# Row means spread by DMA, centring into PSUM, and a new fill and drain in a two-layer graph kernel

**Profile.** One profiled execution on the slowest core, in us unless ns is written; L12 is line 12 of the kernel. 1 busy time (PEld: TensorE's weight loads), 2 busy tenths in 40 slices (PEclk: granted clock), 3 DMA queues, 4 the chain that ended last, 5 costly groups with the idle time before them and its releaser, 6 DMA issues.

```text
span 509.2 us, 11261 instructions
## 1 busy us (share of the span) xinstructions
PE 487.3 (96%) x3304; PEld 447.1 (88%) x3304; DVE 414.4 (81%) x1350; ACT 388.0 (76%) x972; POOL 274.3 (54%) x464
## 2 busy tenths in 40 slices
PE   3799999999999999999999999999999999999975
PEld 3578999999999999999999999999999999999974
DVE  3677899888889988888998888899888889988753
ACT  2578887777888777788877778887777888777753
POOL 2176545656655565665556566555656655565541
PEclk9999999999999999999999999999999999999999
DMA  8012222211222212122221112222211222210001
GB/s 271 28 53 64 83 84 82 62 63 40 82 82 82 82 62 60 43 82 82 82 82 62 62 41 82 82 82 82 62 60 43 82 82 82 82 62 21 23 22 42
DMA packets 36619, 35.80 MB, mean 70 GB/s; under 512 B 2432, under 2 KB 35968, under 8 KB 36608
## 3 DMA queue, kind: packets, MB, share of 16 engines
q1 hardware_dynamic: 36608, 35.66, 22.1%
HBM read 27.27 MB, written 8.39 MB: 70 GB/s over the span
## 4 chain that ended last, share of the span: by engine, by line
PE 92%; ACT 3%; DVE 2%; issue 1%; DMA 1%; POOL 0%; SPq 0%; POOLq 0%; DVEq 0%; ACTq 0%
PE bank L613 85%; PE bank L704 5%; PE bank L667 1%; DMA WabT_raw<-WabT 1%; ACT gT_hi L347 0%; ACT W2g L319 0%; ACT squares L412 0%; DVE zT L485 0%; ACT uT_hi L351 0%; ACT beta_bc L320 0%; ACT h L398 0%; ACT Wab_hi L311 0%; DVE x L525 0%; DVE h_lo L446 0%; ACT Q L338 0%
## 5 line engine op out<-in xcount | busy, mean ns | idle before, releaser
L613 PE MATMUL bank<-W_hi,gT_hi 128*128 128x256 f32 x256 | 72.4, 283 | 2.3 <-DVE A_lo L471 1.4
L446 DVE TENSOR_TENSOR uT_lo<-bank,uT_hi 128x512 fp32r<-128x512 f32 x32 | 22.1, 691 | 62.3 <-ACT uT_hi L351 62.3
L613 PE MATMUL bank<-W_hi,gT_lo 128*128 128x256 f32 x256 | 72.3, 282 | 0.0
L613 PE MATMUL bank<-W_lo,gT_hi 128*128 128x256 f32 x256 | 72.1, 282 | 0.0
L260 POOL TENSOR_TENSOR ve<-mv,eps_ln 128x2 f32<-128x2 f32 x32 | 6.2, 195 | 111.4 <-DVE mv L541 111.4
L613 PE MATMUL bank<-Wab_hi,hT_hi 128*128 128x512 f32 x128 | 53.8, 420 | 7.9 <-DVE hT_lo L477 7.9
L372 ACT ACTIVATE g<-g 128x512 f32<-128x512 f32 x64 | 40.5, 633 | 22.4 <-DVE g L464 21.6
L613 PE MATMUL bank<-W_hi,uT_hi 128*128 128x512 f32 x128 | 50.9, 398 | 1.4 <-DVE uT_lo L446 1.4
L613 PEld LDWEIGHTS bank<-W_hi,gT_hi 128*128 128x128 f32 x256 | 48.7, 190 | 3.9 <-DVE A_lo L471 1.6
L613 PE MATMUL bank<-Wab_hi,hT_lo 128*128 128x512 f32 x128 | 50.9, 398 | 0.0
L613 PE MATMUL bank<-W_hi,uT_lo 128*128 128x512 f32 x128 | 50.7, 396 | 0.0
(11 more groups left out here) (111 smaller groups left out, 1823.6 us busy)
## 6 DMA issues: line engine op xcount, KB each, us to landing
x_s<-x SPq DMA_DIRECT2D x32, 256.0 KB, 2.8
xT_s<-xT SPq DMA_DIRECT2D x32, 256.0 KB, 3.0
adjT_s<-adjT SPq DMA_DIRECT2D x32, 256.0 KB, 3.7
out<-y SPq DMA_DIRECT2D x32, 256.0 KB, 2.1
WabT_raw<-WabT SPq DMA_DIRECT2D x1, 512.0 KB, 5.5
W1T_raw<-W1T SPq DMA_DIRECT2D x1, 512.0 KB, 7.2
W2T_raw<-W2T SPq DMA_DIRECT2D x1, 512.0 KB, 8.2
b_bc<-b SPq DMA_DIRECT2D x1, 256.0 KB, 6.2
```

The lines of the kernel that those rows point to most:

```text
L446: dve.tensor_tensor(out_, whole, hi.bitcast(F32), ALU.subtract).then_inc(lo_ready, 1)
L613: i = pe.matmul(out_[:, 0:rhs.shape[-1]], lhsT, rhs, start=n == 0, stop=n == len(pairs) - 1)
```

**Timings so far.**

| What | Value |
|---|---|
| Time, median of 3 (lowest, highest) | 513.08 us (510.74, 513.67) |
| The profiled execution's own time | 510.99 us |
| Its span, first to last instruction | 509.2 us |
| Mean granted TensorE clock | 0.997 |
| Busy: TensorE, VectorE, ScalarE, GpSimd | 487.3, 414.4, 388.0, 274.3 us |
| Chain that ended last: share of TensorE | 92% |

**Task.**

```python
h = relu(layernorm(x))
x = x + relu(concat([h, (adj @ h) / max(deg, eps)]) @ W.T)      # deg: row sums of adj
h = relu(layernorm(x))
H = (adj != 0); w = adj[0]; Dn = 1 / (H @ w); Be = 1 / H.sum(0) # 0 where the sum is 0
conv(u, W, b) = Dn * (H @ (Be * (H.T @ (u @ W.T)))) + b
g = layernorm(relu(conv(h, W1, b1)), gamma, beta)               # 512 wide
x = x + conv(g, W2, b2) + h
```

**Change tried.** The row means of graph b+4 are written to DRAM by one DMA and read back to all partitions by a second, for all but the first three graphs, which keep the transposes. VectorE then writes x^T minus the mean into a PSUM bank. The aggregation is written in place in PSUM and the residual reads it there, one 256-wide piece at a time. The low half of h2 moves to GpSimd in the steady steps. A, Dn and x have four buffers, hT has two, and the loop holds four steps. The fill and the drain are written out, each with its own order.

```diff
-        x_s = [sb(f"x_s{i}", [P, NC, F]) for i in range(2)]
+        x_s = [sb(f"x_s{i}", [P, NC, F]) for i in range(4)]
...
-        A_hi = [sb(f"A_hi{i}", [P, NC, N], F32R) for i in range(2)]
+        A_hi = [sb(f"A_hi{i}", [P, NC, N], F32R) for i in range(4)]
...
+            def store_means(g):            # SyncE
+                sp.wait_ge(mv1_ready, g.count(1))
+                sp.dma_start(mean_rows[g.slot].rearrange("(c p) -> p c", p=P), mv1[g.slot][:, :, 0],
+                             allow_slow_non_contiguous=True).then_inc(mean_stored[g.slot], 16)
+            def spread_means(g):
+                sp.wait_ge(mean_stored[g.slot], g.spread_count())
+                sp.dma_start(mean_bc[g.slot][:, :],
+                             mean_rows[g.slot].partition_broadcast(P)).then_inc(mean_spread[g.slot], 16)
...
+            def step(b):                   # GpSimd
...
+                if first.exists and done.exists:
+                    h2_low(first)
...
+            def centre_xT(g):              # VectorE, now the first of a step; z_T(g) is in bank 3 from graph 3 on
...
+                    dve.wait_ge(mean_spread[g.slot], g.spread_count())
...
+                        dve.wait_ge(V_lo_ready, g.plus(-1).count(NC))
...
+                dve.tensor_tensor(z_T(g)[:, :, :], xT_s[g.slot][:, :, :], mean.unsqueeze(1).to_broadcast([P, NC, N]),
+                                  ALU.subtract).then_inc(zT_ready, 1)
...
+                for c in range(NC):        # residual
+                    i = dve.scalar_tensor_tensor(out=x1[:, c, :], in0=ps_R[c][:, 0:F], scalar=0.0,
+                                                 in1=x_s[g.slot4][:, c, :], op0=ALU.max, op1=ALU.add)
...
             def step(b):                   # TensorE
...
-                    for c in range(NC):
-                        i = pe.transpose(ps_mean1[:, part(c)], mv1[:, c, 0:1].to_broadcast([P, P]), ident[:, :])
-                    i.then_inc(mean1_ready, 1)
...
+            def fill():
+                pe.wait_ge(const_ready, 1)
+                warm_up(28)
+                mean_row(g0)
+                warm_up(14)
+                pe.wait_ge(wab_ready, 2)
+                QV(g0)
+                mean_row(g1)
+                w2_sums()
+                R(g0)
+                A(g0, 0)
+                A(g0, 1)
+                QV(g1)
+                mean_row(g2)
+                cb_sum()
+            def drain():
+                uT(z1)
+                R(z2)
+                A(z2, 0)
+                hidden(z1)
+                A(z2, 1)
...
+                y_half(z0, 0)
+                g_transposed(z1, 0)
+                g_transposed(z1, 1)
+                y_half(z0, 1)
+                q_raw(z1, 0)
+                uT(z2)
+                q_raw(z1, 1)
+                hidden(z2)
+                y_half(z1, 0)
+                g_transposed(z2, 0)
+                y_half(z1, 1)
+                g_transposed(z2, 1)
+                q_raw(z2, 0)
+                q_raw(z2, 1)
+                y_half(z2, 0)
+                y_half(z2, 1)
```

More of the change, by code:

```diff
@@ L22, in __init__ @@
         self.round, self.off, self.total = round_, off, total
-        self.slot = off % 2
+        self.slot, self.slot4 = off % 2, off % 4
+        self.last = isinstance(round_, int) and off == total - 1
         self.exists = not isinstance(round_, int) or 0 <= off < total
@@ L64, in gnn_two_layers_kernel @@
     out_v = out.rearrange("b (c p) f -> b p c f", p=P)
+    mean_rows = [nc.dram_tensor(f"mean_rows{i}", [N], F32, kind="Internal").ap() for i in range(2)]
     with ExitStack() as ctx:
@@ L172, in gnn_two_layers_kernel, with run @@
          norm2_ready, x1b_ready, h2_lo_ready, q_lo_ready, ypart_ready) = (s[n] for n in names)
[L174 to L180, removed]
-                step(Graph(0, b, B))
[L182 to L186, removed]
+        LOOP_FROM, LOOP_ROUNDS = 1, (B - 5) // 4
+        def run(eng, step, fill, drain):
+            for part in fill:
+                part()
+            with eng.Fori(0, LOOP_ROUNDS) as r:
+                for j in range(4):
+                    step(Graph(r, LOOP_FROM + j, B))
+            for b in range(LOOP_FROM + 4 * LOOP_ROUNDS, B - 2):
+                step(Graph(0, b, B))
+            drain()
+        g0, g1, g2, g3, g4 = (Graph(0, k, B) for k in range(5))
+        z0, z1, z2 = (Graph(0, B - 3 + k, B) for k in range(3))
         block = ctx.enter_context(nc.Block())
@@ new lines, in fill @@
+            def fill():
+                load_x(g0)
+                load_xT(g0)
+                for k in range(NC):
+                    sp.dma_start(WabT_raw[:, k, :], WabT[k * P:(k + 1) * P, :]).then_inc(wab_loaded[k], 16)
+                load_adj(g0)
+                load_x(g1)
+                load_xT(g1)
+                sp.dma_start(W2T_raw[:, :, :], W2T.rearrange("(c p) o -> p c o", p=P)).then_inc(w2_loaded, 16)
+                sp.dma_start(gamma_s[:, :], gamma).then_inc(w2_loaded, 16)
+                sp.dma_start(beta_s[:, :], beta).then_inc(w2_loaded, 16)
+                load_x(g2)
@@ L202, in w1_w2 @@
                     sp.dma_start(b2_bc[:, c, :], b2.partition_broadcast(P)).then_inc(rows_loaded, 16)
[L204 to L221, removed]
+                load_xT(g2)
+                load_adj(g2)
+                store_means(g3)
+            def drain():
+                store_y(z0)
+                store_y(z1)
+                for c in range(NC):
+                    sp.wait_ge(y_last_done, c + 1)
+                    sp.dma_start(out_v[z2.index()][:, c, :], y[z2.slot][:, c, :]).then_inc(y_last_stored, 16)
+                for g in (z0, z1):
+                    sp.wait_ge(y_stored[g.slot], g.dma_count())
+                sp.wait_ge(y_last_stored, 16 * NC)
+            run(sp, step, [fill, lambda: step(g0)], drain)
         @block.gpsimd
@@ L260, in step @@
[L260 to L265, removed]
@@ L266, in step @@
-                if ahead.exists:
[L267 to L279, removed]
+                    norm2(first)
@@ L305, in _, with fill @@
-            run(pool, step, {-3: constants, 0: w2_low})
+                    y_part(first)
+            def fill():
+                constants()
+                rstd_1(g0)
+                wab_low()
+                adj_low(g0)
+                rstd_1(g1)
+                gamma_mean()
+                B_low_first()
+                w_low(g0)
+                w1_low()
+                rstd_1(g2)
+                norm2(g0)
+                adj_low(g1)
+                pool.wait_ge(w2g_ready, 1)
+                pool.wait_ge(w2_mean_ready, 1)
+                pool.wait_ge(h2_lo_ready, 1)
+                w2_centre(0)
+                w2_centre(1)
+                w_low(g1)
+                w2_centre(2)
+                w2_centre(3)
+                pool.wait_ge(rows_loaded, 16 * (1 + NC))
+                y_part(g0)
+                w2_low()
@@ new lines, in h_2, with h2_high, squares_3 @@
+            def h_2(g):
+                act.wait_ge(norm2_ready, g.count(1))
+                for c in range(NC):
+                    i = act.activation(h2[:, c, :], x1[:, c, :], ACT.Relu, scale=rstd2[:, c:c + 1],
+                                       bias=nmr2[:, c:c + 1])
+                i.then_inc(h2_ready, 1)
+            def h2_high(g):
+                act.wait_ge(h2_ready, g.count(1))
+                act.activation(h2_hi[:, :, :], h2[:, :, :], ACT.Copy).then_inc(h2_hi_ready, 1)
+            def squares_3(g_):
+                act.wait_ge(nmean3_ready, g_.count(1))
+                for c in range(NC):
+                    i = act.activation(squares[:, c, :], g[:, c, :], ACT.Square, scale=HID ** -0.5,
+                                       bias=nmean3[:, c:c + 1], accum_out=var3[:, c:c + 1])
+                i.then_inc(var3_ready, 1)
@@ L352, in step @@
-                if first.exists:
-                    act.wait_ge(Be_lo_ready, first.count(1))
-                    for c in range(NC):
-                        i = act.activation(B_lo[:, c, 0:N], HT[:, c, :].bitcast(F32), ACT.Copy,
-                                           scale=Be_lo[:, c:c + 1])
-                    i.then_inc(B_lo_ready, 1)
+                if first.exists and done.exists:
+                    B_low(first)
+                if b.exists:
+                    uT_high(b)
                 if done.exists:
@@ L425, in _, with fill @@
-            run(act, step, {-2: wab})
+                    h_2(first)
+                if ahead.exists:
+                    V_high(ahead, 0)
+                    Q_copy(ahead, 0)
+                if first.exists:
+                    h2_high(first)
+                if ahead.exists:
+                    V_high(ahead, 1)
+                    Q_copy(ahead, 1)
+                if b.exists:
+                    squares_3(b)
+                if ahead.exists:
+                    B_high(ahead)
+            def fill():
+                wab_high(0)
+                wab_high(1)
```

(358 more changed lines are left out.)

689 lines of the change are left out of this document (391 added, 298 removed).

**After the run.** New time over old: 0.9752, so faster.

The changed kernel takes 500.31 us (median of 4, 499.30 to 507.69), the kernel before 513.17 us. The ratio is 0.9752, 95% interval 0.9707 to 0.9797. The profiled execution took 499.48 us, its span 497.7 us. In some executions of the changed kernel and its variants single steps are 7 to 9 us longer; ratios leave out executions that lie over 1.5% above the fastest of their kernel, and step lengths are read from undisturbed steps.

The account below looks back on a forecast made before the run. TensorE was taken to bound the middle, and the chain through other engines the ends. Savings of 6.4 - 1 + 4 + 4 = 13.4 us were to bring 513.08 to about 499.5 us, range 493 to 507.

Parts of the forecast that it names:

- the two at the ends: Fill and drain, where the chain leaves TensorE: about 4 us saved in each.
- the one in the middle: Steady steps: 6.4 us saved by removing the transposes that spread the means, less 1 us for stalls.
- TensorE alone sets that pace, and only work taken from it can shorten it: From 60 to 450 us: TensorE busy for all 390 us, 14.8 us a graph; moving work between other engines gains nothing.
- 29 x 0.22 = 6.4 us, less 1 us for stalls: 29 graphs without the two mean-spreading transposes, 0.22 us a pair; 1 us allowed for stalls from new hand-offs.
- the way to slower: h2's low half through GpSimd, or centring, delays uT or QV: 0.7 us a graph, near 520 us; slower overall 0.05.
- Fill: about 4 us: First R product's end to first uT, 10.6 us: weights' preparation on GpSimd and VectorE saves 4 us (2 to 7).
- Drain: about 4 us: Last graph: bn_stats beside transposes, q_lo on VectorE, y by halves and reordered products save about 4 us (2 to 6).

**Why the prediction was right, and where it was not.**

The forecast was 499.5 us (493 to 507), 13.4 us faster; measured were 500.31 us and 12.9 us. Range and direction held. Of the three terms the two at the ends were right in kind, the one in the middle for a wrong reason. That the total came so close is in part luck. In the traces the terms of 5.4 (6.4 less 1), 4 and 4 us came out as 3.9, 4.5 and 3.1, which is 11.5 us; the other 1.4 us arise because the profiled execution of the kernel before (510.99 us) lies 2.2 us below its median. Later executions of that kernel show granted clocks of 0.984 to 0.997, the longest times at the lowest clocks, and the undisturbed ones of the changed kernel 1.000. Where in the slower ones the time went is not shown.

**Main cause.** Of 11.5 us of span, 7.6 come from the ends: 4.5 us up to the first product (uT) of the third graph, by the new fill, and 3.1 us after uT of graph 30, by the written-out drain. The other 3.9 us come from 28 steady steps that fell from 14.85 to 14.72 us, since the transposes are gone and ScalarE makes the low half of B earlier.

**"TensorE alone sets that pace, and only work taken from it can shorten it": this step failed.** It was read from a window with TensorE busy for 390 of 390 us. With the transposes alone taken out of the kernel before, the time was unchanged (ratio 0.9999) and the step stayed at 14.85 us. In each step the first A product waited for the low half of B, which ScalarE made only after copying uT; the transposes stood in that wait. The page before could not show it, as the transposes filled the wait; with them gone, 26 waits of 0.22 us showed as 1.5 us of idle time in 390 us, because the modelled end of one matmul (0.28 us long) reaches over the next start (0.12 us on). The changed ScalarE makes that low half first. With this order alone undone in the changed kernel the step was 14.87 us. The removal is worth nothing without the order; the order without the removal was not tried.

**"29 x 0.22 = 6.4 us, less 1 us for stalls": 3.9 us.** Both parts were mis-sized. The pair and the late A product together cost 0.33 us a step. About 0.2 us came back, most of it at QV, which began when VectorE's low half of hT was done. The changed VectorE puts the low half of the first A piece ahead of it (0.48 us); moved back behind it, the step was 14.58 us, 0.06 us above the 14.52 that the pair and the late product would leave, and what holds these 0.06 us is open. h2's low half on GpSimd, feared as the way to slower, held up no steady step: uT follows the product before it at the usual 0.12 us.

**"Fill: about 4 us": 4.5 us.** The prediction looked for it between the end of R and the first uT. That stretch fell from 10.6 to 7.3 us, and the order of VectorE carries this: with centring and low half of graph 1 put back ahead of graph 0's residual, the stretch took 11.3 us, the first uT came 4.1 us later, and none of that was recovered by the third graph. Another 2.7 us, which the sum did not hold, were gained ahead of that stretch. Read from the traces, and not tried by a run: TensorE's first QV began 1.5 us earlier (10.58 instead of 12.12) and took 3.0 instead of 4.4 us, at a granted clock of 1.00 instead of 0.5 to 0.74, with warm-up transposes that now leave 0.8 us idle ahead of it and not 5.7. Against this, 1.4 us were lost in steps 0 and 1, where TensorE waits for graph 1's residual (1.4 us; before, it waited 0.9 us at these transposes) and uT's low half (0.5 us), among others. So 4.5 us is the right size by terms that the estimate did not have.

**"Drain: about 4 us": 3.1 us.** With the pipeline's own steps in place of the written-out drain the last two graphs took 33.0 us, with it 30.07, before 33.19. Which of its parts (bn_stats, q's low half on VectorE, y by halves, the order of products) gave how much was not tried.

**What to carry to other kernels.**

A busy share of 100% on a pipelined engine does not say that nothing holds it: compare the start times of neighbouring matmuls with their usual spacing, and look at what ended just before each jump. An instruction that fills a wait is free, and taking it out pays only when the wait goes too. Write fill and drain as orders of their own, and read them from the start of a fixed product per graph.

**What the runs showed of the hardware.**

**With the means spread by DMA and x loaded a step earlier, the queue became irregular.** The median landing of x went from 2.8 to 10.8 us after its issue, the time of all packets from 22.1% to 42.6% of 16 engines' span, and now and then a store of y came late. In the run with VectorE's low half of A moved, GpSimd waited 5.8 us for its buffer, and TensorE then for q's low half (timelines of GpSimd and TensorE):

```profile
90.90 1.26 POOL L405 TENSOR_TENSOR y<-x,b_bc 128x512 f32<-128x512 f32 x1 [5.82 <-DMA out<-y]
```

```profile
95.02 0.58 PE L1047 MATMUL bank<-q_hi,A_hi 128*128 128x256 f32 x1 [4.89 <-POOL q_lo L358]
```

TensorE's clock fell to 0.5, its 1.2 GHz level, in that idle time and came back later (windows of TensorE: length, busy, granted clock, DMA, GB/s); a wait of 4.9 us cost 7.8 us of step, 22.34 instead of 14.58.

```profile
88.00:89.50 1.50, 1.50 (x9) 1.00 0.33 25
89.50:94.90 5.40, 0.63 (x5) 0.91 0.70 103
94.90:96.00 1.10, 0.98 (x4) 0.50 0.45 93
96.00:106.00 10.00, 10.00 (x57) 0.76 0.14 36
```

The reads of the row are not the main reason: with them left out the packets' share was still 39.8%, for the bytes of the kernel before. The stores of the means, in single 4-byte elements, and the deeper prefetch were not told apart. None of the four executions without the reads had a long step; of the changed kernel's own four, one is longer by the time of such a step, and of the variants that keep the reads most are. So the reads may have a part in the late stores, but four executions do not show it.

**VectorE and GpSimd held each other up.** VectorE's cast of a 128x2 tile took 1.03 us (the median of 32 as well) where it took 0.15 before, and ended within 0.1 us of GpSimd's h2 low half (timelines of the changed kernel, GpSimd then VectorE):

```profile
215.75 1.29 POOL L377 TENSOR_TENSOR h_lo<-h,h_hi 128x512 fp32r<-128x512 f32 x1 [1.20 <-ACT h_hi L557]
...
216.04 1.03 DVE L810 CAST Be_hi<-Be 128x2 fp32r<-128x2 f32 x1
```

The Trainium skill, page "SBUF — State Buffer", section "Who interferes with whom", says that a VectorE cast may use the port pair it shares with GpSimd, and that the loser waits for the whole instruction; the trace agrees, with 0.88 us. TensorE shows no wait behind this cast, so the steady step did not pay for it. The other way round, GpSimd's small root took 1.21 us (median) instead of 0.69; in the step that begins at 202.85 it started 0.03 us behind VectorE's centring (203.48 and 203.45).
